# A decoder layer: mixing's first projection inside preparation, and attention's first tile inside cross-attention

**Trace summary.** The page is one execution under the profiler, slowest core; times in us unless marked ns, Lnnn a source line. Parts: engine busy times, 40 slices in busy tenths (PEclk is TensorE's granted clock), DMA queues, the critical chain, the costliest instruction groups (busy, mean ns, idle before and its releaser), DMA issues.

```text
span 1232.6 us, 24890 instructions
## 1 busy us (share of the span) xinstructions
PE 992.5 (81%) x7366; PEld 740.9 (60%) x7367; DVE 955.7 (78%) x2172; ACT 747.3 (61%) x1885; POOL 603.2 (49%) x639
## 2 busy tenths in 40 slices
PE   0486866536989998968999999972999999999990
PEld 0342433325767777745566666652888888888880
DVE  6739999997888888737999988746777767776773
ACT  5844434405888888814667776541666666666663
POOL 2839776853444444411566767542434343333333
PEclk9878888867998999968999999995999999999996
DMA  5850010131333333124122222110112121212124
GB/s 200 336 201 0 1 35 0 34 111 57 113 115 121 124 130 132 52 87 199 54 80 69 69 69 69 61 56 24 31 38 39 36 43 32 43 32 43 32 31 145
DMA packets 53493, 96.77 MB, mean 79 GB/s; under 512 B 9840, under 2 KB 41584, under 8 KB 52928
## 3 DMA queue, kind: packets, MB, share of 16 engines
q1 hardware_dynamic: 45328, 83.35, 19.5%
q0 software_dynamic: 8112, 12.78, 5.9%
HBM read 66.37 MB, written 29.74 MB: 78 GB/s over the span
## 4 chain that ended last, share of the span: by engine, by line
PE 45%; DVE 33%; issue 10%; POOL 5%; ACT 3%; DMA 2%; DVEq 0%; ACTq 0%; POOLq 0%; SPq 0%
PE banks L2074 15%; PE banks L2084 10%; DVE mix_sums L651 4%; DVE carry L638 2%; DVE peak L1131 2%; DVE carry L641 2%; DVE whole_stat L234 2%; PE banks L1378 2%; DVE probs L1134 2%; DVE whole_stat L235 2%; PE banks L1356 2%; PE banks L885 1%; PE banks L1393 1%; PE banks L1401 1%; PE banks L911 1%
## 5 line engine op out<-in xcount | busy, mean ns | idle before, releaser
L2168 DVE SCALAR_TENSOR_TENSOR expert_gate<-banks,expert_steps,expert_chunk 128x128 f32<-128x128 f32 x546 | 165.0, 346 | 97.9 <-ACT expert_chunk L2130 90.0
L2074 PE MATMUL banks<-expert_parts,levels 128*128 128x128 bf16 x3276 | 228.5, 220 | 7.1 <-issue 6.0
L2074 PEld LDWEIGHTS banks<-expert_parts,levels 128*128 x3276 | 202.4, 98 | 47.8 <-issue 20.1
L2084 PE MATMUL banks<-down,up 128*128 x546 | 176.2, 406 | 0.0
L2130 ACT COPY expert_chunk<-banks 128x256 f32<-128x256 f32 x273 | 101.7, 373 | 97.7 <-PE banks L2074 94.0
L2239 POOL DMA_INDIRECT summed_d<-expert_y,expert_target x39 | 62.5, 1604 | 178.6 <-ACT expert_y L2140 175.6
L499 PE MATMUL banks<-x_turned,w_rkv 128*128 128x512 f32 (+1 forms) x192 | 101.6, 689 | 39.4 <-DVE weight L632 38.9
L2134 ACT ACTIVATE silu<-expert_gate,expert_steps 128x128 f32<-128x128 f32 x273 | 110.7, 406 | 21.8 <-DVE expert_gate L2168 19.8
L1100 POOL TENSOR_TENSOR whole<-whole_level,whole_stat 128x896 bf16<-128x896 f32 x32 | 53.3, 1686 | 101.6 <-DVE whole_level L1171 101.6
L2175 DVE SCALAR_TENSOR_TENSOR up<-expert_gate,expert_steps,silu 128x128 f32<-128x128 f32 x273 | 94.8, 347 | 8.2 <-ACT silu L2134 8.2
L499 PEld LDWEIGHTS banks<-x_turned,w_rkv 128*128 128x128 f32 x192 | 41.7, 223 | 97.0 <-issue 96.0
(11 more groups left out here) (265 smaller groups left out, 2483.2 us busy)
## 6 DMA issues: line engine op xcount, KB each, us to landing
whole_raw<-in_weight_jobs SPq DMA_DIRECT2D x16, 896.0 KB, 5.1
levels_d<-whole_t SPq DMA_DIRECT2D x16, 448.0 KB, 2.8
levels<-levels_d SPq DMA_DIRECT2D x16, 448.0 KB, 3.5
raw<-in_weight_jobs SPq DMA_DIRECT2D x6, 896.0 KB, 4.7
numbers_d<-turned SPq DMA_DIRECT2D x6, 896.0 KB, 6.4
down<-in_weight_jobs SPq DMA_DIRECT2D x5, 896.0 KB, 5.5
normed_d<-normed_parts SPq DMA_DIRECT2D x16, 192.0 KB, 1.8
attend_w<-numbers_d SPq DMA_DIRECT2D x3, 896.0 KB, 6.4
```

The costliest lines, as they stand in the source:

```text
L2074: last = pe.matmul(banks[:, at, (m * DC + c) * ROWS:(m * DC + c + 1) * ROWS], levels[:, bass.ds(expert * (2 * JOB) + (m * JOB + (f * DC + ...
L2084: last = pe.matmul(banks[:, Y + j, 0:D], up[j][:, f, :], down[:, bass.ds(expert * JOB + f * D, D)], start=(f == 0), stop=(f == FC - 1))
L2168: last = dve.scalar_tensor_tensor(out=gate[slot(j, f)][:, m, :], in0=halves(at)[:, m, 1, :], scalar=steps[j][:, m, 1, f:f + 1], in1=chunk[ ...
```

**Old kernel.**

| what | value |
|---|---|
| three runs | 1234.10, 1231.79, 1233.48 us; median 1233.48 |
| profiled execution | 1234.32 us, span 1232.6 us |
| busy share of the span | PE 81%, PEld 60%, DVE 78%, ACT 61%, POOL 49% |
| mean granted TensorE clock | 0.911 |
| chain that ended last | PE 45%, DVE 33%, issue 10%, POOL 5%, ACT 3%, DMA 2% |

**Reference program.**

```python
rkv = einsum('btc,dc->btd', x, rkv_w)           # mixing: r, k, v, forward and backward
...
def step(carry, kv):                            # a scan over time with a running maximum
    num, den, mx = carry
    k_t, v_t = kv
    ku = k_t + u
    m = maximum(mx, ku)
    e1 = exp(mx - m)
    e2 = exp(ku - m)
    y = (e1 * num + e2 * v_t) / (e1 * den + e2)
    mw = mx + w
    mn = maximum(mw, k_t)
    return ((exp(mw - mn) * num + exp(k_t - mn) * v_t, exp(mw - mn) * den + exp(k_t - mn), mn), y)
out = sigmoid(r) * wkv(k, v, -exp(time_decay), time_first)
...
scores = einsum('bhqd,bhkd->bhqk', q, k) / sqrt(D_K)    # cross-attention, 16 heads of 16
...
xn = rms(hidden_states, g1)                     # self-attention, 8 query and 2 key heads of 128
q, k, v = xn @ qgroup(w_q).T, xn @ qgroup(w_k).T, xn @ qgroup(w_v).T
k = qgroup(k)                                   # rounded to 4 bits in groups of 128
q, k = q * cos + rot_half(q) * sin, k * cos + rot_half(k) * sin
v = qgroup(v)
scores = where(causal, einsum('bhqd,bhkd->bhqk', q, k) / sqrt(HD), NEG)
...                                             # then top 2 of 8 experts, 4-bit weights
```

**Modification.** Unit 0's buffers of mixing move to memory that preparation leaves alone. The projection of unit 0 is put ahead of turning job 4, its gate and values ahead of ACT's copies of job 5, and job 5 is turned into the same banks as job 4. Attention's four programs become generators: they are advanced at marked places in cross-attention's last two tiles, and run on after it. Attention's first tile uses other banks there, rows 0 and 1 are loaded earlier, and only ACT still waits for `begun`.

```diff
+    def first_bank(j, n):
+        return 4 if n == PREPARED - 1 else 4 * (j % 2)
...
         def take_tiles(j, n, i):
             act.wait_ge(stored[j], 16 * i + 16)
+            if n == PREPARED - 2:
+                k.mix_opening["decay"](act)
+            if n == PREPARED - 1:
+                k.mix_opening["gate"](act)
...
         def element(j, n, i, more):
+            if n == PREPARED - 2:
+                pe.wait_ge(bank_read, n * BANKS_JOB + BANKS_JOB)
+                k.mix_opening["project"](pe)
             pe.wait_ge(dequantised, n + 4)
             for b in range(BANKS_JOB):
 
-                if j == 0:
+                if j == 0 or n == PREPARED - 1:
                     pe.wait_ge(bank_read, n * BANKS_JOB + b + 1)
-                if j == 2:
+                elif j == 2:
                     pe.wait_ge(bank_read, (n - 1) * BANKS_JOB + b + 1)
...
+    def open_projection(pe):
+        pe.wait_ge(k.first_loads, 16 * FIRST_LOADS)
+        project(pe, 0, 0, 0, False)
...
-        project(0, 0, 0, False)
-        project(0, 1, 1, False)
+        project(pe, 0, 1, 1, False)
...
+        soften(0, 0)
         act.wait_ge(k.begun, k.begins["mix"])
-        act.wait_ge(k.mix_loads, 16 * LOADS)
-        act.activation(step_decay[:, :], decay[:, :], ACT.Exp).then_inc(decay_ready, 1)
-        begin(0, 0)
         begin(1, 1)
...
         gaps(0, 0)
+        dve.wait_ge(k.begun, k.begins["mix"])
+        for p in range(2):
+            st.did(dve.memset(carry[p][:, :, 0:1], 0.0))
         gaps(1, 1)
...
         def step(j, n, i, prev, more):
+            if more == 1:
+                for m in range(2):
+                    sp.wait_ge(k.cross_stored[m], 32)
+                    k.load_attend_rows(sp, k.row_in[m], k.row_loaded[m], m)
...
             if more:
                 front(1 - j, n + 1, i + 1)
+            else:
+                pe.wait_ge(qk_read, B)
+                k.open_attend("pe", pe)
             tiles(0)
             sums(j, 0, n)
             tiles(1)
             turn_probs(1, n)
             if more:
                 scores(1 - j, 0, n + 1)
+            else:
+                pe.wait_ge(scores_read, 2 * B)
+                k.open_attend("pe", pe)
             tiles(2)
             sums(j, 1, n)
             tiles(3)
+            if not more:
+                k.open_attend("pe", pe)
...
             tiles(1)
+            if not more:
+                k.open_attend("act", act)
             collect(1, n)
             tiles(2)
             if more:
                 round_part(1 - j, n + 1, 2)
             tiles(3)
             if more:
                 soften(0, n + 1)
+            else:
+                k.open_attend("act", act)
...
+            if more == 1:
+                k.open_attend("pool", pool)
+            if not more:
+                k.open_attend("pool", pool)
...
             if more:
                 take_values(1 - j, n + 1)
+            if more == 1:
+                k.open_attend("dve", dve)
+            if not more:
+                k.open_attend("dve", dve)
...
         in_steps(step, dve, st, 2 * (5 + 6))
+        k.open_attend("dve", dve)
         join_stats(1, B - 1)
...
+    X_FIRST, Q_FIRST = 1, (1, 4)
...
-        turn_x(0)
+        turn_x(0, X_FIRST)
+        yield
         project_kv(0, True)
-        project_q(0, True)
+        yield
+        project_q(0, Q_FIRST)
+        yield
         turn_x(1)
...
-        take_x(0)
+        take_x(0, X_FIRST)
+        yield
         round_kv(0)
+        yield
+        act.wait_ge(k.begun, k.begins["attend"])
         take_x(1)
...
         scale(0, "xn", 0)
+        yield
         scale(0, "xn", 1)
+        yield
...
         x_stats(0, 0, 0)
         x_norm(0, 0)
+        yield
         x_stats(1, 1, 0)
+        kv_stats(0)
         x_norm(1, 1)
-        kv_stats(0)
-        for m in range(2):
-            rotate_q(0, m)
+        yield
         kv_scale(0, 0)
         rotate_k(0, 0)
+        for m in range(2):
+            rotate_q(0, m, Q_FIRST)
+        yield
         x_stats(0, 2, 1)
```

More of the change, by code:

```diff
@@ L156, in __init__ @@
         self.x_group = self.buffer(self.mix_inputs, "x_group", [GB, D])
+        self.step_decay = self.buffer(self.mix_inputs, "step_decay", [UNITS])
+        self.top_keys = [self.buffer(self.mix_inputs, f"top{p}", [GB, S + 1]) for p in range(2)]
+        self.unit_weight = [self.buffer(self.mix_inputs, f"weight{u}", [4, GT]) for u in range(2)]
+        self.first_gate = self.buffer(self.mix_inputs, "gate0", [GT])
+        self.first_values = self.buffer(self.mix_inputs, "values0", [GT])
+        self.first_loads = self.semaphore("first_loads")
         self.mix_loads = self.semaphore("mix_loads")
@@ L175, in begin, with load_mix_half @@
         sp.sem_inc(self.begun, 1)
[L177 to L178 removed]
+    def load_mix_half(self, sp, src, dst, c, loads):
+        sp.dma_start(dst[:, c, :], src[c * P:(c + 1) * P, :]).then_inc(loads, 16)
     def load_mix_small(self, sp):
@@ L301, in sync @@
             if n == 0:
-                k.load_mix_half(sp, t["rkv_t"], k.w_rkv, 0)
+                k.load_mix_half(sp, t["rkv_t"], k.w_rkv, 0, k.first_loads)
             if n == 1:
-                k.load_mix_half(sp, t["rkv_t"], k.w_rkv, 1)
+                k.load_mix_half(sp, t["rkv_t"], k.w_rkv, 1, k.first_loads)
             if n == 2:
-                k.load_mix_half(sp, t["x_fwd_t"], k.x_turned[0], 0)
-                k.load_mix_half(sp, t["x_fwd_t"], k.x_turned[0], 1)
+                k.load_mix_half(sp, t["x_fwd_t"], k.x_turned[0], 0, k.first_loads)
+                k.load_mix_half(sp, t["x_fwd_t"], k.x_turned[0], 1, k.first_loads)
                 k.load_mix_small(sp)
             if n == 3:
-                k.load_mix_half(sp, t["x_bwd_t"], k.x_turned[1], 0)
-                k.load_mix_half(sp, t["x_bwd_t"], k.x_turned[1], 1)
+                k.load_mix_half(sp, t["x_bwd_t"], k.x_turned[1], 0, k.mix_loads)
+                k.load_mix_half(sp, t["x_bwd_t"], k.x_turned[1], 1, k.mix_loads)
             if n >= 2:
@@ L355, in take_tiles @@
                 act.copy(turned[j][:, 4 * b:4 * b + tiles, :],
-                         banks[:, 4 * (j % 2) + b, 0:tiles * P].rearrange("p (a b) -> p a b", a=tiles)).then_inc(bank_read, 1)
+                         banks[:, first_bank(j, n) + b, 0:tiles * P].rearrange("p (a b) -> p a b", a=tiles)).then_inc(bank_read, 1)
         def element(j, n, i, more):
@@ L384, in element @@
         def element(j, n, i, more):
+            if n == PREPARED - 2:
+                pe.wait_ge(bank_read, n * BANKS_JOB + BANKS_JOB)
+                k.mix_opening["project"](pe)
             pe.wait_ge(dequantised, n + 4)
             for b in range(BANKS_JOB):
-                if j == 0:
+                if j == 0 or n == PREPARED - 1:
                     pe.wait_ge(bank_read, n * BANKS_JOB + b + 1)
-                if j == 2:
+                elif j == 2:
                     pe.wait_ge(bank_read, (n - 1) * BANKS_JOB + b + 1)
                 for a in range(min(4, TILES - 4 * b)):
-                    last = pe.transpose(banks[:, 4 * (j % 2) + b, a * P:(a + 1) * P], level[j][:, 4 * b + a, :], k.ident)
+                    last = pe.transpose(banks[:, first_bank(j, n) + b, a * P:(a + 1) * P], level[j][:, 4 * b + a, :], k.ident)
                 last.then_inc(tiles_turned, 1)
@@ L411, in mix_stage @@
     decay, first, x_group, group_in = k.decay, k.first, k.x_group, k.group_in
-    LOADS = 9
+    LOADS, FIRST_LOADS = 5, 4
     with ExitStack() as own:
[L414 to L418, removed]
+        step_decay, top = k.step_decay, k.top_keys
+        weight = k.unit_weight + [k.buffer(own, f"weight{u}", [4, GT]) for u in range(2, UNITS)]
+        gate = [k.first_gate] + [k.buffer(own, f"gate{u}", [GT]) for u in range(1, UNITS)]
+        values = [k.first_values, k.buffer(own, "values1", [GT])]
         new_value = [k.buffer(own, f"new_value{p}", [2, GT]) for p in range(2)]
@@ L461, in in_groups, with project, take_gate, open_decay @@
             emit(u, N - UNITS + u, GROUPS - 1, False, True)
+    def project(pe, g, u, n, wait=True):
+        d, c = u // DC, u % DC
+        if wait:
+            pe.wait_ge(vr_ready, n - 1)
+            pe.wait_ge(gaps_ready, n - 1)
+        for m in range(3):
+            for kc in range(DC):
+                col = (3 * d + m) * D + c * P
+                last = pe.matmul(banks[:, 3 * (u % 2) + m, :], w_rkv[:, kc, col:col + P],
+                                 x_turned[d][:, kc, bass.ds(g * GT, GT)], start=(kc == 0), stop=(kc == DC - 1))
+        last.then_inc(rkv_ready, 1)
+    def take_gate(act, u, n):
+        p = u % 2
+        act.wait_ge(rkv_ready, n + 1)
+        act.wait_ge(unit_done, n + 1)
+        act.activation(gate[u][:, :], banks[:, 3 * p, :], ACT.Exp, scale=-1.0)
+        if not (isinstance(n, int) and n == 0):
+            act.wait_ge(new_ready, 2 * n + 2)
+        act.copy(values[p][:, :], banks[:, 3 * p + 2, :]).then_inc(vr_ready, 1)
+    def open_decay(act):
```

(58 more changed lines are left out.)

5 lines of the change are left out of this document (2 added, 3 removed).

**Outcome.** The kernel now needs 1.1% less time.

The changed kernel takes 1217.84 us (median of four runs, 1216.55 to 1219.13), the kernel before 1232.63 us beside it (four runs, 1228.02 to 1234.10): ratio 0.9886, 95% interval 0.9857 to 0.9916, so 14.8 us by the medians. The profiled execution took 1217.11 us, its span is 1215.4 us in place of 1232.6, and the mean granted clock 0.912 in place of 0.911.

A forecast was written before the change was run, and what follows sets the result against it. No engine was taken as full at preparation's end; serial starts at two seams, on PE's projection and before attention's first masking, were to bound it: 1233.5 - 6.5 - 10 = 1217 us, between 1209 and 1227.

The forecast's parts named there:

- First seam: 6.5 us forecast: Preparation to mixing: projecting unit 0 earlier brings unit 1's keys near 76 to 79 us, not 83.66; gain between 4 and 8.
- PE's projection, 8.0 us: End of preparation: unit 0's projection on PE lies on the path; it could start about 57.6 us instead of 70.57.
- The slip of jobs 4 and 5: End of preparation: the early projection delays turning these jobs, but ACT can catch up by about 70.5 to 73 us.
- Second seam: 10 us forecast: Cross-attention to attention: first masking comes near 550.5 us instead of 560.59; gain between 5 and 13.
- against 6 forecast: Attention's start: only turning Q and K and the scores remain before masking, about 6 us.
- the ones that were named: Cross-attention's end: KV before last head sums, Q before turning last heads, DVE's rotations before last join; about 6 us later.
- The third that was named: Cross-attention's end: DVE runs in order, so its rotations stand ahead of the last join; no size of its own given.
- the 6 us of the forecast: Cross-attention's end: with the inserted work it should end about 6 us later, near 545 us.
- The slower rival: Both drains pay inserted work in full (about 8 and 16 us), only about 16 us saved: about 1241 us; chance slower 0.05.

**Why the prediction was right.**

It forecast 1217 us, from 1209 to 1227; 1217.84 us were measured, and 1215.37 us in a second measurement.

- **The main cause.** The changed kernel is 14.8 us faster because two serial starts no longer wait for the stage before to end: mixing's first reciprocal comes 7.1 us earlier, and attention's first masking 16.7 us earlier, 9.6 of which were won at the second seam. With mixing's part alone the kernel took 1221.2 us, with attention's part alone 1224.0 us, beside 1229.7 us before; the ratios multiply to 0.988, that of the whole.
- **First seam: 6.5 us forecast, 7.1 found, for half the reason.** The prediction put it all on PE's projection, 8.0 us, and counted when the keys of unit 1 reach DVE; these came at 76.51 us in place of 83.66, as forecast. With the projection alone moved and unit 0's other work left behind the stage's opening, PE was no later, yet the first reciprocal came at 96.9 us, 3.7 us earlier and not 7.1. The other 3.4 us are DVE's gaps and ACT's weights of unit 0, which the change also hides in the drain. What the two engines had to do next, one behind the other, was missing from the sum; that it did not show in the time is luck, for the change happened to hide this work as well. The slip of jobs 4 and 5 was seen rightly: the last copy ended at 71.0 us in place of 70.5.
- **Second seam: 10 us forecast, 9.2 to 9.6 found.** From the release of attention to its first masking there were 22.0 us before and 7.3 after, against 6 forecast, and that release came 5.5 us later than the 7.5 us won at the first seam alone would have put it, against 6.
- **Half of those 5.5 us are not the ones that were named.** The prediction had KV, attention's keys and values, hold up the last head sums of cross-attention and Q the turning of its last heads. Against the kernel before, KV cost nothing: the last heads were normalised 7.9 us earlier where the first seam's shift alone is 7.5, as the last 16 head sums took 1.91 us at the higher clock level and had taken 3.54 at the lower. In two versions the clock fell in this tile with KV in it (with PE's projection alone early, and with mixing's gate and values behind the last copies of preparation). There the stretch from cross-attention's last clip of weights to these heads took 15.8 us, against 13.3 before and 13.9 with mixing's part alone, so KV cost 2 to 2.5 us, at the low end of the 2 to 4 that were estimated. Q cost about 0.5 us, again with the clock up where it had been down: the product that the last join takes ended 3.8 us after the heads were divided by their totals in place of 3.3. The third that was named is the one that counted, DVE's rotations of Q ahead of the last join, 2.5 us. Not foreseen were a last norm of 1.34 us in place of 0.41 while POOL rotated Q, and a store of the last rows of 3.75 us in place of 1.71. Together these are 5.5 us (-0.4 + 0.5 + 2.5 + 0.9 + 2.0). That they come so near to the 6 us of the forecast is luck: the clock took away from the named terms about what the norm and the store added. With the rotations moved behind that join the norm was back at 0.41 us, and the kernel took 1212.7 us beside 1215.4 for the change.
- **The slower rival did not come.** It had the drains pay for every insertion. In the last tile of the kernel before, DVE waited 8.55 us in one piece, and its share of the inserted work went into that wait, of which 4.73 us were left. Where PE's products were put behind the tile instead of between its parts, the first masking came 7.9 us later. The clock was down in that run, which costs about 2.9 us in this tile, and DVE, whose order was left as it was, then waited for KV ahead of the last heads. So the place of the insertions keeps the drain's price low; by how much, without the clock's part and DVE's wait, is not shown.

**What to carry to other kernels.**

At a seam between stages, list for every engine what it must do before the first step on the chain, not only for the engine that ends its wait last: here moving the projection alone brought half. Put the inserted work into waits that are already there, and behind the last stage's final join and store, since what stands ahead of them delays the release of the next stage: moving one group of rotations past it was worth 2.6 us at that point. Judge changes of a few us by the starts of the same instructions in two traces, counted from a common one, when runs of a single kernel spread over 9 us.

**What the hardware showed that was not expected.**

- **The clock in the last tile differs with what ran long before it.** With the same cross-attention code it fell to 0.50 at about 519 us in one kernel and stayed at 1.00 to 530 us in another that differs only in preparation and mixing; the stretch from the last clip to the last heads took 15.8 and 12.9 us. The Trainium skill, "TensorE: Matmul & The Clock Gate", section "Part 1: The HAM clock gate", says that the monitor behind the clock runs freely and does not start with the kernel. These two traces agree with that but cannot show it, as the tile also began 4 us later in the one than in the other. Whether the inserted products count too is open. Among the four traces whose last clip came at nearly the same time (509.3 to 509.7 us), the last 16 head sums took 3.54 us in the two without the products between the parts of the tile and 1.91 us in the two with them. But in the former the clock fell at about 515 us, and by then only the turning of x, 0.38 us of PE, had been inserted in the latter. Whether the spread of the kernel before comes from this was not tried.
- **A norm that waits for POOL.** A DVE operation of 128x256 took 0.41 us alone and 1.34 us in the six traces in which it began just after POOL's rotation of 128x512. The Trainium skill, "SBUF — State Buffer", section "SBUF: two separate sides", describes a port pair that DVE and GpSimd hold by turns for a whole instruction. The traces agree: POOL's rotation began at 531.29, DVE's norm at 531.36, and it ended at 532.70, soon after POOL had gone from the first of its two operations to the second (532.51). DVE's next operation of that size, 0.41 us in the kernel before, took 1.48 us beside the second.
- **Loading code can hold up a store.** The store of the last 128 KB took 1.7 us in five traces, that of the kernel before among them, and 3.2 to 3.8 us in five others, both of the changed kernel among them. In each of these latter five instruction queue q8 moved a packet in the same stretch, in none of the first five. DMA view of the changed kernel, 532 to 537 us (queue: packets, MB, share of 16 engines; issue, KB, us to landing):

```profile
q8 instruction: 1, 0.02, 2.1%
...
crossed_d<-crossed SPq DMA_DIRECT2D x1, 128.0 KB, 3.8
```

The kernel with the projection alone early, 539 to 542 us:

```profile
q1 hardware_dynamic: 144, 0.13, 12.5%
...
crossed_d<-crossed SPq DMA_DIRECT2D x1, 128.0 KB, 1.7
```

The Trainium skill, "Runtime: NRT & Kernel Launch", section "Instruction fetch mechanics", says that each sequencer fetches its code in blocks of 16 KiB over a DMA queue of its own, and that this is mostly hidden. The packet of 0.02 MB agrees with the block; here it coincides with about 2 us that are not hidden, as the next stage waited for that store. The single packets of the changed kernel's trace show where the time went. Of the sixteen packets of 4 bytes that close this store, fifteen ran between 533.93 and 534.09 us and the sixteenth at 536.00; the code packet of 16384 bytes ran from 533.62 to 535.30. In the other four traces with a code packet the sixteenth came 1.4 to 2.0 us behind the rest as well; in the five without one all sixteen ran within 0.2 us. So one share in sixteen was held up. That the code packet did it is inferred from these ten traces; no run moved the fetch by itself.
